# First normalisation in place in the big buffer, another order in the state space, expert gate by four column tiles

### What does this kernel compute?

```python
# x: [4, 4096, 1024]; D = 1024, N = 64 states, 16 experts, 2 of them per row
def attn(x):                                 # called on layernorm(x)
    xn = (x - mean(x)) / sqrt(var(x) + eps) * gamma + beta
    dA = exp(-exp(log_A) * exp(log_dt)[:, None]); dB = B * exp(log_dt)[:, None]
    h_t = dA * h_(t-1) + dB * u_t            # scan over t, per feature, u = xn
    y_t = sum_n(C * h_t) + D_param * u_t
    return x + y @ W_out.T + b_out
x = x + attn(layernorm(x))
def ffn(x):
    scores = softmax(x @ gate_w.T); groups of experts, the two best -> weights, idx
    y = sum over the two experts of (silu(x@We1+be1) * (x@We3+be3)) @ We2 + be2, weighted
    z = (silu(x @ ws1 + bs1) * (x @ ws3 + bs3)) @ ws2 + bs2
    return y + z
x = x + ffn(layernorm(x))
```

### What was edited?

The four XI buffers go: all 32 row tiles are loaded straight into U by loads issued at once (even ones by SyncE, odd ones by ScalarE), the small constants behind them in SyncE's queue, and the six parameter tiles by GpSimd. The statistics are taken in batches of 2, 4, 6, 8, 8 and 4 tiles; the two nested normalisations' scale comes from one square root in place of two; VectorE applies everything in two operations per tile, and GpSimd adds nothing. The factor that the residual needs is computed once after the last batch. In the state space GpSimd multiplies GP of a block before it makes the next block's exponents, ScalarE's order follows, and the 47 zero stores move into the output projection, three per row tile; the W_out load moves ahead of the last output store. The gate's 16 columns are padded to 32 and become the stationary side; four column tiles of TensorE each take 512 rows, and the logits are then copied and transposed back.

```diff
+LNB = ((0, 2), (2, 6), (6, 12), (12, 20), (20, 28), (28, 32))
...
-        XI = [at("XI%d" % i, 32768 + 1024 * i, 1024) for i in range(4)]
...
-            t.wait_ge(p_u, 2 * NT)
+            t.wait_ge(u_ok, 2 * NT)
...
-            for j in range(NT):
-                t.wait_ge(s_xt, j + 1)
-                for dcc in range(8):
-                    o = dcc * 512 + (j % 4) * 128
-                    ins = t.matmul(bank(4)[:, j * 16:(j + 1) * 16], XT[j // 4][:, o:o + 128],
-                                   gwT[:, dcc * 16:(dcc + 1) * 16], start=dcc == 0, stop=dcc == 7,
-                                   skip_group_check=True)
+            t.wait_ge(s_xt, NT)
+            for dcc in range(8):
+                for g in range(4):
+                    ins = t.matmul(bank(4)[32 * g:32 * g + 32, :], gwT[:, dcc * 32:(dcc + 1) * 32],
+                                   XT[g][:, dcc * 512:(dcc + 1) * 512], start=dcc == 0, stop=dcc == 7,
+                                   tile_position=(0, 32 * g), skip_group_check=True)
             ins.then_inc(t_g, 1)
+            t.wait_ge(v_lgt, 1)
+            for k in range(4):
+                ins = tr(bank(5)[:, k * 128:(k + 1) * 128], LG[:, k * 128:(k + 1) * 128], KE[:, :],
+                         k == 0, k == 3)
+            ins.then_inc(t_gt, 1)
...
+            for j in range(1, 2 * NT, 2):
+                s.dma_start(out=u_tile(j), in_=x_src(j)).then_inc(ld_x[batch_of(j)], 16)
             s.wait_ge(ld_p1, 16 * 6)
             for ten in (P1A, P1T, P2A, P2T):
                 s.activation(ten[:, :], ten[:, :], AF.Exp).then_inc(s_exp, 1)
             s.activation(A128[:, :], A128[:, :], AF.Exp).then_inc(s_a128, 1)
 
 
-            for g in range(8):
-                for j in (4 * g + 1, 4 * g + 3):
-                    if j >= 4:
-                        s.wait_ge(v_u, j - 3)
-                    s.dma_start(out=XI[j % 4][:, :], in_=x_src(j)).then_inc(ld_x[j % 4], 16)
-                for j in range(4 * g, 4 * g + 4):
-                    s.wait_ge(ld_x[j % 4], 16 * (j // 4 + 1))
+            for k in range(len(LNB)):
+                a, e = LNB[k]
+                s.wait_ge(ld_x[k], 16 * (e - a))
+                for j in range(a, e):
                     if j > 0:
                         s.wait_ge(s_stat, 2 * j)
-                    s.activation(JNK[:, :], XI[j % 4][:, :], AF.Square,
+                    s.activation(JNK[:, :], u_tile(j), AF.Square,
                                  accum_out=STA[:, S_SQ + j:S_SQ + j + 1]).then_inc(s_stat, 1)
                     s.wait_ge(s_stat, 2 * j + 1)
-                    s.activation(JNK[:, :], XI[j % 4][:, :], AF.Copy,
+                    s.activation(JNK[:, :], u_tile(j), AF.Copy,
                                  accum_out=STA[:, S_SUM + j:S_SUM + j + 1]).then_inc(s_stat, 1)
-                s.wait_ge(v_rin, 2 * g + 1)
-                s.activation(STA[:, S_R1 + 4 * g:S_R1 + 4 * g + 4], STA[:, S_T1 + 4 * g:S_T1 + 4 * g + 4],
-                             AF.Sqrt).then_inc(s_rt, 1)
-                s.wait_ge(v_rin, 2 * g + 2)
-                s.activation(STA[:, S_T1 + 4 * g:S_T1 + 4 * g + 4], STA[:, S_T1 + 4 * g:S_T1 + 4 * g + 4],
-                             AF.Sqrt).then_inc(s_rt, 1)
+                s.wait_ge(v_rin, k + 1)
+                s.activation(STA[:, S_S + a:S_S + e], STA[:, S_T1 + a:S_T1 + e], AF.Sqrt).then_inc(s_rt, 1)
+            s.wait_ge(v_q1, 1)
+            s.activation(STA[:, S_Q1:S_Q1 + 16], STA[:, S_T2:S_T2 + 16], AF.Sqrt).then_inc(s_q1, 1)
...
             decays(1)
-            s.wait_ge(p_u, 2 * NT)
+            s.wait_ge(u_ok, 2 * NT)
             entries(0)
+            entries(1)
+            decays(2)
             for b in range(NB):
-                if b + 1 < NB:
-                    entries(b + 1)
-                if b + 2 < NB:
-                    decays(b + 2)
                 s.wait_ge(t_it, b + 1)
                 if b > 0:
                     s.wait_ge(v_tr, b)
                 s.activation(SEV[:, :], bass.AP(PY[b % 2], 128, [[1024, 128], [512, 2], [192, 2], [1, 64]]),
                              AF.Copy, scale=FLC[:, 0:1]).then_inc(s_sv, 1)
+                if b + 3 < NB:
+                    decays(b + 3)
                 if b > 0:
                     outputs(b - 1)
+                if b + 2 < NB:
+                    entries(b + 2)
             outputs(NB - 1)
...
             v.wait_ge(t_gw, 1)
-            v.tensor_copy(gwT[:, :], PS[2][:, 0:128]).then_inc(v_gw, 1)
+            v.memset(gwT[:, :], 0.0).then_inc(seq.up(), 1)
+            v.wait_ge(v_seq, seq.n)
+            v.tensor_copy(bass.AP(gwT, 0, [[256, 128], [32, 8], [1, 16]]),
+                          bass.AP(PS[2], 0, [[512, 128], [16, 8], [1, 16]])).then_inc(v_gw, 1)
...
-            for g in range(8):
-                def st(c0):
-                    return STA[:, c0 + 4 * g:c0 + 4 * g + 4]
-
-                v.wait_ge(s_stat, 2 * (4 * g + 4))
-                v.tensor_scalar_mul(st(S_MU), st(S_SUM), 1.0 / D).then_inc(seq.up(), 1)
-                v.tensor_scalar_mul(st(S_T0), st(S_SQ), 1.0 / D).then_inc(seq.up(), 1)
...
-                for j in range(4 * g, 4 * g + 4):
-                    dst = u_tile(j)
-                    v.tensor_scalar(dst, XI[j % 4][:, :], STA[:, S_MU + j:S_MU + j + 1],
-                                    STA[:, S_S + j:S_S + j + 1], ALU.subtract, ALU.mult).then_inc(seq.up(), 1)
-                    v.wait_ge(v_seq, seq.n)
-                    v.tensor_tensor(dst, dst, GAM[:, :], ALU.mult).then_inc(v_u, 1)
+
+            def st(c0, k):
+                return STA[:, c0 + LNB[k][0]:c0 + LNB[k][1]]
+
+            def variances(k):
+                v.wait_ge(s_stat, 2 * LNB[k][1])
+                v.tensor_scalar_mul(st(S_MU, k), st(S_SUM, k), 1.0 / D).then_inc(seq.up(), 1)
+                done(v.scalar_tensor_tensor(st(S_T0, k), st(S_SUM, k), 1.0 / D / D, st(S_SUM, k), ALU.mult, ALU.mult))
+                done(v.scalar_tensor_tensor(st(S_V1, k), st(S_SQ, k), 1.0 / D, st(S_T0, k), ALU.mult,
+                                            ALU.subtract))
+                done(v.tensor_scalar(st(S_T0, k), st(S_V1, k), 1.0 + EPS, EPS * EPS, ALU.mult, ALU.add))
+                v.reciprocal(st(S_T1, k), st(S_T0, k)).then_inc(v_rin, 1)
+
+            def factors(k):
+                v.wait_ge(s_rt, k + 1)
+                done(v.tensor_tensor(st(S_T1, k), st(S_S, k), st(S_S, k), ALU.mult))
+                done(v.tensor_tensor(st(S_T1, k), st(S_T0, k), st(S_T1, k), ALU.mult))
+                done(v.tensor_scalar(st(S_T1, k), st(S_T1, k), -0.5, 1.5, ALU.mult, ALU.add))
+                done(v.tensor_tensor(st(S_S, k), st(S_S, k), st(S_T1, k), ALU.mult))
+
+            def applied(k):
+                for j in range(LNB[k][0], LNB[k][1]):
+                    v.scalar_tensor_tensor(u_tile(j), u_tile(j), STA[:, S_MU + j:S_MU + j + 1], GAM[:, :],
+                                           ALU.subtract, ALU.mult).then_inc(v_gm, 1)
+                for j in range(LNB[k][0], LNB[k][1]):
+                    v.wait_ge(v_gm, j + 1)
+                    v.scalar_tensor_tensor(u_tile(j), u_tile(j), STA[:, S_S + j:S_S + j + 1], BET[:, :],
+                                           ALU.mult, ALU.add).then_inc(u_ok, 1)
+
+            variances(0)
+            factors(0)
+            v.wait_ge(ld_gam, 32)
+            for k in range(len(LNB)):
+                if k + 1 < len(LNB):
+                    variances(k + 1)
+                applied(k)
+                if k + 1 < len(LNB):
+                    factors(k + 1)
+
+
+            def q16(c0):
+                return STA[:, c0:c0 + 16]
+
+            done(v.tensor_scalar_add(q16(S_T0), q16(S_V1), EPS))
+            v.reciprocal(q16(S_T2), q16(S_T0)).then_inc(v_q1, 1)
+            v.wait_ge(s_q1, 1)
+            done(v.tensor_tensor(q16(S_T1), q16(S_Q1), q16(S_Q1), ALU.mult))
+            done(v.tensor_tensor(q16(S_T1), q16(S_T0), q16(S_T1), ALU.mult))
+            done(v.tensor_scalar(q16(S_T1), q16(S_T1), -0.5, 1.5, ALU.mult, ALU.add))
+            done(v.tensor_tensor(q16(S_Q1), q16(S_Q1), q16(S_T1), ALU.mult))
+            done(v.tensor_tensor(q16(S_MR), q16(S_MU), q16(S_Q1), ALU.mult))
+            v.tensor_scalar_add(q16(S_Q1), q16(S_Q1), 1.0).then_inc(v_qm, 1)
...
+            v.wait_ge(p_xb, NT)
             v.wait_ge(t_g, 1)
-            v.wait_ge(p_xb, NT)
-            done(v.tensor_copy(ra(RT_OR, c256), bank(4)[:, 0:256]))
+            v.tensor_copy(LG[:, :], bank(4)).then_inc(v_lgt, 1)
+            v.wait_ge(t_gt, 1)
+            done(v.tensor_copy(ra(RT_OR, [[64, 4], [16, 4], [1, 16]]),
+                               bass.AP(PY[0], 512, [[1024, 128], [32, 4], [128, 4], [1, 16]])))
...
-            g.wait_ge(ld_gam, 32)
-            for j in range(2 * NT):
-                g.wait_ge(v_u, j + 1)
-                g.tensor_tensor(u_tile(j), u_tile(j), BET[:, :], ALU.add).then_inc(p_u, 1)
-
```

(103 more changed lines are left out.)

### What does the profiler show before the change?

The page is one execution under the profiler, slowest core; times in us unless marked ns, Lnnn a source line. Parts: engine busy times, 40 slices in busy tenths (PEclk is TensorE's granted clock), DMA queues, the critical chain, the costliest instruction groups (busy, mean ns, idle before and its releaser), DMA issues.

```text
span 2844.4 us, 38987 instructions; the slowest of 8 cores (2823.3 to 2844.4 us)
## 1 busy us (share of the span) xinstructions
PE 2389.7 (84%) x15632; PEld 1297.0 (46%) x15632; DVE 802.8 (28%) x1319; ACT 479.5 (17%) x745; POOL 650.4 (23%) x388
## 2 busy tenths in 40 slices
PE   0001877788688899999999699999999999999999
PEld 0000766677444457444444244444444444444444
DVE  3645666667333322200000011111111111111142
ACT  3232444444111120000000010011001100110000
POOL 1334555556254430032000000000000000000020
PEclk9999999999899996999999899999999999999999
DMA  3222556653653322064011934722732633262883
GB/s 107 80 67 74 136 154 157 164 161 104 184 185 119 118 93 93 30 236 163 23 36 33 318 139 175 296 104 79 310 136 81 254 129 142 82 214 105 290 264 132
DMA packets 131362, 410.10 MB, mean 144 GB/s; under 512 B 21728, under 2 KB 62688, under 8 KB 126320
## 3 DMA queue, kind: packets, MB, share of 16 engines
q1 hardware_dynamic: 103824, 225.11, 25.0%
q0 software_dynamic: 25056, 174.10, 17.0%
q10 hardware_dynamic: 2304, 8.39, 1.0%
HBM read 512.12 MB, written 108.27 MB: 218 GB/s over the span
## 4 chain that ended last, share of the span: by engine, by line
PE 75%; issue 6%; DVE 6%; POOL 5%; DMA 4%; ACT 3%; SPq 0%; DVEq 0%; ACTq 0%; POOLq 0%
PE ps L444 23%; PE py L429 11%; PE ps L342 8%; PE ps L376 6%; PE ps L378 6%; PE ps L262 5%; PE py L399 4%; POOL GP L1011 4%; DVE U L700 3%; PE py L489 2%; PE ps L472 2%; PE ps L474 2%; PE py L357 2%; PE py L241 2%; PE ps L241 1%
## 5 line engine op out<-in xcount | busy, mean ns | idle before, releaser
L262 PE MATMUL ps<-GP,E 32*128 32x128 f32 x4096 | 147.4, 290 | 330.3 <-POOL GP L1011 313.3
L262 PEld LDWEIGHTS ps<-GP,E 32*128 32x128 f32 x4096 | 134.0, 198 | 348.9 <-issue 348.9
L342 PE MATMUL ps<-WOT,YG 128*128 128x512 f32 x512 | 224.9, 598 | 7.8 <-DMA WOT<-wot 7.8
L444 PE MATMUL ps<-X1a,XTE 128*128 128x512 f32 x512 | 224.1, 596 | 0.0
L444 PE MATMUL ps<-X1b,XTE 128*128 128x512 f32 x512 | 222.4, 592 | 0.0
L714 DVE TENSOR_TENSOR MB<-ps,MK 128x512 f32<-128x512 f32 x256 | 177.6, 764 | 136.5 <-PE ps L262 136.5
L444 PE MATMUL ps<-X1c,XTE 128*128 128x512 f32 x480 | 208.5, 592 | 0.0
L376 PE MATMUL ps<-XT,WS 128*128 128x512 f32 x384 | 197.1, 595 | 0.0
L378 PE MATMUL ps<-XT,WS 128*128 128x512 f32 x384 | 196.6, 593 | 0.0
L994 POOL TENSOR_TENSOR E<-LA,IO 128x1056 f32<-128x1056 f32 x64 | 140.1, 2189 | 194.5 <-PE ps L262 191.8
L399 PE MATMUL py<-WS,HTS 128*128 128x512 f32 x384 | 165.3, 592 | 0.0
(11 more groups left out here) (216 smaller groups left out, 2816.2 us busy)
## 6 DMA issues: line engine op xcount, KB each, us to landing
LAB<-lad SPq DMA_DIRECT2D x64, 512.0 KB, 5.2
xsd<-ZB SPq DMA_DIRECT2D x47, 512.0 KB, 6.6
XS<-xsd SPq DMA_DIRECT2D x47, 512.0 KB, 5.5
ysd<-YB SPq DMA_DIRECT2D x47, 512.0 KB, 3.2
ytd<-YST SPq DMA_DIRECT2D x256, 32.0 KB, 1.9
YG<-ytd SPq DMA_DIRECT2D x4, 2048.0 KB, 10.7
XL<-xo SPq DMA_DIRECT2D x16, 512.0 KB, 6.0
WS<-ws SPq DMA_DIRECT2D x2, 4096.0 KB, 29.7
```

The costliest lines, as they stand in the source:

```text
L262: ins = t.matmul(PS[q][:, g * 128:g * 128 + 128], past, GP[b % 4][r, k * 128:k * 128 + 128], start=nh == 0, stop=nh == 1, tile_position=(3 ...
L342: ins = t.matmul(PS[2 * (ti % 2) + h][:, :], YG[tt % 2][:, dcc * 512 + k * 128:dcc * 512 + k * 128 + 128], WOT[:, dcc * 1024 + h * 512:dcc ...
L444: ins = t.matmul(PS[2 + h][:, :], XTE[:, c * 128:(c + 1) * 128], X1[s % 3][:, o:o + 512], start=c == 0, stop=c == 7, skip_group_check=True)
```

### How long did it take before?

| what | value |
|---|---|
| time, median | 2845.77 us |
| profiled execution, its time | 2845.79 us |
| its span on the slowest core | 2844.4 us |
| TensorE busy | 2389.7 us (84%) |
| VectorE, ScalarE, GpSimd busy | 802.8, 479.5, 650.4 us |
| TensorE instructions, 0 to 240 us | 8 |
| TensorE instructions, 240 to 300 us | 395, busy 18.73 us |
| TensorE instructions, 420 to 600 us | 3856, busy 143.24 us |
| one LAB load of 512 KB, issue to landing | 5.2 us |
| one zero store to xsd, 512 KB (47 in all) | 6.6 us |
| DMA rate over the first 60 us | 125 GB/s, in its busy 1.5 us slices 249 to 341 GB/s |
| one block of the state space on TensorE | 160 instructions |

### What was expected?

Three shortened stretches lie on the path that sets the end, with TensorE busy behind them, so savings should reach the span: 2846 - 75 - 70 - 43 - 5 = 2653 us; predicted 2655, range 2600 to 2725.

### Faster or slower?

The kernel now needs 5.3% less time.

The changed kernel took 2692.57 us (median of 4 runs, 2689.33 to 2695.03). The ratio to the kernel before, run beside it, is 0.9474, 95% interval 0.9453 to 0.9496.

The account below looks back on a forecast made before the run.

Parts of the forecast that it names:

- Normalisation, forecast 75 us: Ahead of the state space: without ScalarE's 115 us wait for VectorE, its start falls from about 280 to near 205 us.
- The forecast's catch: Normalisation: gate weights, last in the load queue, delay VectorE's first variance and hold ScalarE after two tiles, to about 80 us.
- 80, 77, 9 and 32: Normalisation, in us: wait for gate weights, 30 tiles of two passes, turns, and VectorE's last two batches of 12 tiles.
- Gate, forecast 43 us: Gate: 256 small instructions of 54.4 us become 32 matmuls of about 8 us, plus 3 for copy and transposes.
- Zero stores in the projection, forecast hidden: Output projection: about 15 us per tile and DMA a third busy, so the 47 moved stores of 6.6 us each hide.
- The way to a slower kernel that the forecast named: Projection: zero stores ahead of the residual rows add 310 us, state space no shorter, 3033 us in all; slower 0.02.
- State space, forecast 70 us: State space, 64 blocks: GP made a block earlier and zero stores gone cut a block from about 7.4 to 6.3 us.
- W_out load, forecast 5 us saved: W_out load: issuing it earlier gives some 5 us.

### Why was the prediction nearly right, and where it was not?

The time was forecast at 2655 us with a range of 2600 to 2725, and the kernel took 2692.6 (before 2845.8, and 2844.0 beside it). It became faster because three stages ahead of a part that is bound by TensorE got shorter: the normalisation by 73 us, the state space by 43.5, the gate by 43. The last output stores, held up behind the W_out load, gave 5 back.

- **Normalisation, forecast 75 us, measured 73.** This is the largest part. With this part of the change alone the kernel took 2767 to 2772 us beside 2844. The mechanism held: four small row buffers had made ScalarE wait 115 us for VectorE, whose gamma multiply took 1.22 us with GpSimd idle and 3.17 us with GpSimd's addition beside it, and takes 1.27 us now. The forecast's catch was there as well: the gate weights, last in the queue, came at 68 us (about 80 forecast) and held ScalarE for 31 us. With the constants ahead of the rows the state space started at 176 us in place of 199. That the sum came so near is in part luck. It took the start before at 280 us (272 measured) and after at 205 (199 measured), and the two errors cancel. Its terms do not give 205 either: 80, 77, 9 and 32 are 198, and 30 tiles of two passes at 1.242 us are 75, not 77. On the slowest core ScalarE went on at 73 us, needed 80 us for the 30 tiles, VectorE went on for 41 (32 forecast), and the first matmul came 7 us later, which the forecast did not list.
- **Gate, forecast 43 us, measured 43.** 256 small instructions of 54.4 us became 64 of 9.5 us, and copy and transposes added 1.5. The forecast did not look at the clock: on every core the old gate ran at half clock (0.50) throughout, and the new one had full clock back after 3 to 5 us. So part of the 43 us is probably clock; how much is open, as no run has the old gate at full clock. The four column tiles overlap in full. Groups of four matmuls follow each other every 0.85 us at half clock and every 0.43 us at full clock, and 0.43 us is what a single matmul of 512 rows takes in the shared feed-forward part that follows, at full clock. The Trainium skill (TensorEngine Tiling (Array Packing), Theoretical Speedup) gives up to 4 times for a dimension of at most 32; the trace agrees, four matmuls in the time of one.
- **Zero stores in the projection, forecast hidden, measured hidden.** The projection took 285.6 us before and after, and 285.0 with the stores taken out of it again. The way to a slower kernel that the forecast named, 310 us added there, did not come about.
- **State space, forecast 70 us, measured 43.5: the step that failed.** The forecast said that with GP (the product from which TensorE makes the convolution kernels) ready a block earlier and the stores gone, TensorE, VectorE and GpSimd would each need about 6 us and a block 6.3. It came to 6.6 (424.6 / 64). Busy in the kernel before were TensorE 5.9 us a block, VectorE 5.2 and GpSimd 4.0; after the change VectorE has 6.2, because one of its operations now takes longer. The two edits also had other shares than the reasoning suggests. With the order of GpSimd and ScalarE put back alone, the state space took 433.2 us, 8.6 more; with the zero stores put back alone 450.2, 25.6 more. The two are nearly additive: with both put back it was 458.3. So most of the gain in this stage comes from the stores' leaving it.
- **How the stores cost their 25 us.** The only wait that the forecast named for them was ScalarE's for LAB, the input that is loaded for each block. These loads do land sooner without the stores (4.3 to 4.6 us in place of 5.0 to 5.2), and under the old order ScalarE's waits for them fall from 46.6 to 22.4 us. But what lengthens the stage is TensorE. With the stores in it, TensorE stands still for 35.0 us per core without a wait that the profile names, nearly always in the middle of a group of matmuls, against 6.1 us without the stores (old order: 20.6 and 1.2), and 131 of the 139 stops of over 0.8 us end 2.1 to 2.6 us after the start of a packet of its own instructions. It is also busy 13 us longer, with 39 us of the stage at half clock in place of 24. Its waits for other engines shrink by 16 us meanwhile. So what the stores mainly hold up is the arrival of TensorE's own instructions; by what mechanism in the queues is not seen.
- **What the new order lost.** It did end TensorE's wait of about 1 us a block for GP. Part of that went to the clock: the stage has 24 us at half clock per core, and 5 with the old order. And GpSimd's two operations now lie where VectorE makes the scan's coefficients, and that small operation, with both inputs in the on-chip buffer, went from 0.45 to 2.16 us on average, 4.1 us where it met both (slowest cores). The masks stand behind it, and TensorE waited 48 us for them. The forecast took each engine's busy time from the old overlap and never asked what would run beside what, though for the normalisation it had used the very effect. With that operation done once for all blocks the kernel took 2664.5 us, its state space 391 us, 33.5 less; up to 27 us of that can be the operation's own time. In a run with the LAB loads left out, one core found a rhythm in which the operation met nothing (0.44 us) and had a state space of 367.6 us, the seven others, at 2.1 to 2.2 us, 416 to 427; that is one core of one execution. The loads of LAB were not the limit there, though ScalarE waited 57 us for them: leaving them out gave 5 us on the median core. The Trainium skill (SBUF — State Buffer, under Who interferes with whom) has the rule: a VectorE instruction with two inputs in SBUF (the on-chip buffer) contends with a GpSimd instruction that reads SBUF, and the one that issues first holds the shared ports for its whole length. By that rule, the trace agrees: the masks, with one of their two inputs in PSUM (TensorE's output banks), kept 0.71 us (0.76 before) beside the same GpSimd work.
- **W_out load, forecast 5 us saved, measured 5 lost.** It was issued ahead of the last output stores in the same queue; they landed in 13.75 us in place of 1.71, and the rows that the projection needs are read only after them. With the load put back behind them the gap fell from 31.5 to 26.4 us, the 26.5 of before, though the projection behind it was 2.9 us longer.

The forecast's miss of 38 us is nearly all in two terms: 26.5 us in the state space and 10 at the W_out load.

### What carries over to other kernels?

When an order of two engines is changed, write down which instructions will now run at the same time, and not only who waits for whom: a 0.45 us operation took 2.2 us because it met GpSimd's reads. A load or store that nobody waits for is not free: moving 47 zero stores out of the loop gave 25 us where reordering the engines gave 9, and one 4 MB load issued ahead of stores that somebody waits for lengthened a gap by 5. When an engine stands still where the kernel has no wait, look whether its instructions come late. And look at the granted clock of both sides before a saving is put down to fewer instructions: the old gate ran at half clock throughout. Constants that a first small instruction needs belong ahead of the bulk, and after a forecast by stages each stage should be checked on its own.

### What did the runs show of the hardware that was not expected?

- VectorE's multiply of 128x256 took 0.42 us alone and 1.9 to 4.4 us when it began during a GpSimd operation; it then ended about 0.3 us after GpSimd's, once after two in a row. Under the old order it was the scan that stretched, 1.23 us on average where it is 0.72 now; with the order put back alone it was 1.2 us again and the multiply 0.45.
- The same program had two rhythms of the state space, 367.6 us on one core and 416 to 427 on seven, in one execution.
- Issuing the first 8 of its tile loads took ScalarE 4.66 us, the next 8 took 24.93 us (12.0 to 13.1 with the constants first), so an engine can be held for long by issuing alone; ScalarE's first work came at 30.8 us.
- TensorE's instructions come in 16 KB packets of about 253. With a zero store in every block 139 stops of more than 0.8 us were counted over 8 cores, without the stores 22, and without the LAB loads either none.
- In the state space of the kernel before, TensorE had 31 us at half clock per core (median); with the stores gone and the old order 5. A block that half clock touched took 9.5 us there in place of 6.9.
